# A transformer layer on one core: a store to scratch issued first in SyncE's step, and row maxima turned and split earlier in a unit

**Profiler page.** How to read it: one execution, slowest core, us unless ns; L and a number is a source line. 1 busy time by engine, 2 the same in 40 slices (tenths; PEclk the granted TensorE clock), 3 DMA queues, 4 the chain that set the end, 5 groups by cost and what they waited for, 6 DMA issues and landing times.

```text
span 2452.9 us, 48193 instructions
## 1 busy us (share of the span) xinstructions
PE 2258.4 (92%) x13084; PEld 1192.8 (49%) x13084; DVE 2036.2 (83%) x3982; ACT 1644.1 (67%) x3073; POOL 1391.3 (57%) x1184
## 2 busy tenths in 40 slices
PE   5899999999999999999999999999999999999995
PEld 3445444555455455444455444455545545554443
DVE  5788888889888888888888888888888988997762
ACT  2467767667677676767667777676767776776653
POOL 5336665556665455666555665555666655566224
PEclk8789999999999999999999999999999999999877
DMA  6433455543455543454543355553345554334400
GB/s 152 95 86 95 91 108 115 120 98 90 83 103 120 121 101 89 94 108 103 120 108 91 85 107 103 120 121 90 94 87 104 120 121 109 92 100 79 94 27 22
DMA packets 133559, 243.09 MB, mean 99 GB/s; under 512 B 24848, under 2 KB 79760, under 8 KB 120976
## 3 DMA queue, kind: packets, MB, share of 16 engines
q1 hardware_dynamic: 133264, 239.56, 44.3%
HBM read 136.71 MB, written 83.89 MB: 90 GB/s over the span
## 4 chain that ended last, share of the span: by engine, by line
PE 58%; DVE 12%; issue 10%; DMA 10%; SPq 5%; ACT 3%; DVEq 1%; POOL 1%; ACTq 0%; POOLq 0%
PE d_ps L957 23%; PE st_ps L895 16%; PE pv_ps L927 11%; DMA q_st<-mparts 9%; PE s_ps L913 7%; DVE mx L693 5%; SPq L325 5%; PE d_ps L951 2%; DVE xrT L792 2%; ACT probs L652 1%; ACT parts L585 1%; DVE ynT L719 1%; DVE mparts L706 1%; PE d_ps L943 1%; DVE stats L749 1%
## 5 line engine op out<-in xcount | busy, mean ns | idle before, releaser
L652 ACT ACTIVATE probs<-st_ps 128x512 f32<-128x512 f32 x2048 | 1153.8, 597 | 702.5 <-PE st_ps L895 693.9
L693 DVE TENSOR_REDUCE mx<-s_ps 128x1 f32<-128x512 f32 x2048 | 1341.7, 679 | 327.0 <-PE s_ps L913 321.5
L895 PE MATMUL st_ps<-q_st,k_st 50*128 50x512 f32 x2048 | 820.1, 465 | 96.6 <-DMA q_st<-mparts 47.2
L913 PE MATMUL s_ps<-k_st,q_st 48*128 48x512 f32 x2048 | 865.9, 483 | 46.3 <-DVE mx L693 38.5
L895 PEld LDWEIGHTS st_ps<-q_st,k_st 50*128 50x128 f32 x2048 | 333.6, 190 | 616.2 <-ACT probs L652 324.0
L927 PE MATMUL pv_ps<-probs,v_ext 128*32 128x512 f32 x4096 | 563.9, 623 | 0.0
L913 PEld LDWEIGHTS s_ps<-k_st,q_st 48*128 48x128 f32 x2048 | 352.0, 190 | 127.0 <-DVE mx L693 105.2
L473 POOL TENSOR_TENSOR rs<-ve,mhalf 128x2 f32<-128x2 f32 x128 | 89.7, 701 | 435.9 <-DVE mean L761 435.9
L465 POOL TENSOR_TENSOR f_lo<-yn,f_hi 128x512 fp32r<-128x512 f32 x128 | 164.2, 1293 | 115.5 <-ACT f_hi L620 115.5
L458 POOL TENSOR_TENSOR f_lo<-attnT,f_hi 128x512 fp32r<-128x512 f32 x64 | 86.9, 1358 | 200.4 <-ACT f_hi L608 200.3
L435 POOL TENSOR_TENSOR parts<-parts 128x1024 fp32r<-128x1024 f32 x62 | 147.4, 2377 | 65.8 <-ACT parts L585 65.8
(11 more groups left out here) (118 smaller groups left out, 3962.6 us busy)
## 6 DMA issues: line engine op xcount, KB each, us to landing
parts_scratch<-parts SPq DMA_DIRECT2D x64, 1024.0 KB, 5.1
q_st<-parts_scratch SPq DMA_DIRECT2D x128, 256.0 KB, 6.4
k_st<-parts_scratch SPq DMA_DIRECT2D x128, 256.0 KB, 7.4
xn<-in_L_attn_x_dram SPq DMA_DIRECT2D x32, 512.0 KB, 5.9
q_st<-parts_scratch SPq DMA_DIRECT2D x128, 128.0 KB, 7.8
k_st<-parts_scratch SPq DMA_DIRECT2D x128, 128.0 KB, 8.1
attnT<-attn SPq DMA_DIRECT2D x512, 32.0 KB, 2.0
y<-in_L_attn_x_dram SPq DMA_DIRECT2D x32, 512.0 KB, 8.9
```

The lines of the kernel that those rows point to most:

```text
L652: nc.scalar.activation(probs[:, u % SLOTS, j, :], st_ps[:, n % 2, :], ACT.Exp, scale=float(D) ** -0.5).then_inc(exp_done, 1)
L693: nc.vector.tensor_reduce(mx[:, col:col + 1], s_ps[:, n % 2, :], AX.X, ALU.max).then_inc(max_done, 1)
L895: nc.tensor.matmul(st_ps[:, n % 2, :], k_st[par][row:row + SROWS + MROWS, slot, c * P:(c + 1) * P], q_st[par][row:row + SROWS + MROWS, slo ...
L913: nc.tensor.matmul(s_ps[:, n % 2, :], q_st[at][row:row + SROWS, slot, qc * P:(qc + 1) * P], k_st[at][row:row + SROWS, slot, :], start=True ...
```

**Timings so far.**

| what | value |
|---|---|
| time, median of 3 runs | 2461.25 us (2447.2 to 2461.93) |
| time of the profiled execution | 2454.73 us |
| its span | 2452.9 us |
| TensorE matmuls busy | 2258.4 us, 92% |
| VectorE busy | 2036.2 us, 83% |
| ScalarE busy | 1644.1 us, 67% |
| GpSimd busy | 1391.3 us, 57% |
| mean granted TensorE clock | 0.952 |
| chain that ended last: DMA `q_st<-mparts` | 9% |
| chain that ended last: SyncE at the line that issues it | 5% |

**Task.**

```python
# attention, 16 heads of 16 channels
xn = layernorm(x)
q, k, v = rope(xn @ Wq.T), rope(xn @ Wk.T), xn @ Wv.T
att = softmax(einsum('bhqd,bhkd->bhqk', q, k) / sqrt(16))
x = x + einsum('bhqk,bhkd->bhqd', att, v).reshape(b, t, 256) @ Wu.T + bu
# channel mix
y = layernorm(x)
y_prev = y shifted by one token, zeros first
xr, xk = mu_r * y + (1 - mu_r) * y_prev, mu_k * y + (1 - mu_k) * y_prev
out = x + sigmoid(xr @ W_r.T) * (square(relu(xk @ W_k.T)) @ W_v.T)
```

**Patch.** SyncE issues the store of the second half of `parts` (k) first in a step, instead of after the store of the output; and the load of the next `x` goes ahead of the copy of group 2's maxima. TensorE turns a group's maxima right after the unit's dense piece, instead of at the unit's end. VectorE splits them earlier: group 1 after row maxima (1, 3) and (2, 0) instead of (2, 1) and (2, 2); group 2 at (5, 3) and (6, 0) instead of (6, 0) and (6, 1); group 3 at (9, 2) and (9, 3) instead of (10, 1) and (10, 2); group 0 of the next sequence at (13, 2) and (13, 3) instead of (14, 1) and (14, 2). One shift moves from (9, 3) to (10, 0), and the second statistics of x from (13, 3) and (14, 0) to (14, 1) and (14, 3).

```diff
                         sp.dma_start(scratch[half, t]...
 
+                store_parts(b.plus(1), 1 - par, 1)
                 move_attn(b.plus(-1), 3)
                 move_max(b, 1)
                 store_out()
-                store_parts(b.plus(1), 1 - par, 1)
                 load_stacks(0)
+                load_x()
                 move_max(b, 2)
-                load_x()
                 load_stacks(1)
                 move_attn(b, 0)
                 load_residual()
...
-                          (1, 3): [(normalise, prev, 3, 2)],
-                          (2, 1): [(split_max, b, 1, 0)], (2, 2): [(split_max, b, 1, 1)],
+                          (1, 3): [(normalise, prev, 3, 2), (split_max, b, 1, 0)], (2, 0): [(split_max, b, 1, 1)],
...
-                          (5, 0): [(stats2_of, 0, 0)], (5, 1): [(stats2_of, 0, 1)], (5, 3): [(residual, 1)],
-                          (6, 0): [(split_max, b, 2, 0)], (6, 1): [(split_max, b, 2, 1)],
+                          (5, 0): [(stats2_of, 0, 0)], (5, 1): [(stats2_of, 0, 1)], (5, 3): [(residual, 1), (split_max, b, 2, 0)],
+                          (6, 0): [(split_max, b, 2, 1)],
...
-                          (9, 3): [(shift, 1, 0), (shift, 1, 1)],
-                          (10, 1): [(split_max, b, 3, 0)], (10, 2): [(split_max, b, 3, 1)],
+                          (9, 2): [(split_max, b, 3, 0)], (9, 3): [(split_max, b, 3, 1), (shift, 1, 0)],
+                          (10, 0): [(shift, 1, 1)],
...
-                          (13, 3): [(stats1_of, 1, 0)], (14, 0): [(stats1_of, 1, 1)],
-                          (14, 1): [(split_max, nxt, 0, 0)], (14, 2): [(split_max, nxt, 0, 1)],
+                          (13, 2): [(split_max, nxt, 0, 0)], (13, 3): [(split_max, nxt, 0, 1)],
+                          (14, 1): [(stats1_of, 1, 0)], (14, 3): [(stats1_of, 1, 1)],
...
                         if j == 1:
                             dense(u, 0)
                             dense(u, 1)
+                            if u in MAX_T:
+                                d, g = MAX_T[u]
+                                row_max_T(b.plus(d), g)
                     if u == 0:
                         values(b.plus(-1), 1 - par, UNITS - 1)
                     else:
                         values(b, par, u - 1)
-                    if u in MAX_T:
-                        d, g = MAX_T[u]
-                        row_max_T(b.plus(d), g)
```

More of the change, by code:

```diff
@@ L851, in step @@
                     extras[5, 0] = [(first_rope, 0), (first_rope, 1), (first_low, 0)]
-                    extras[7, 3] = extras.pop((8, 3)) + extras.pop((9, 1)) + extras.pop((13, 3)) + extras.pop((14, 0))
+                    extras[7, 3] = extras.pop((8, 3)) + extras.pop((9, 1)) + extras.pop((14, 1)) + extras.pop((14, 3))
                     extras[8, 0] = [(first_low, 1)]
```

**Outcome.** About level: a run takes 0.41% less time than it did.

The changed kernel takes 2447.95 us (2441.33 to 2457.04, 20 runs), the kernel before 2460.24 us beside it (2447.2 to 2468.47, 20 runs). The ratio is 0.9959, with a 95% interval of 0.9943 to 0.9974: faster by 0.4%, where 2390 us (2.9% less) were forecast. The profiled execution after has a span of 2439.6 us (2452.9 before) and a mean granted clock of 0.957 (0.952 before).

The account below looks back on a forecast made before the run. TensorE, busy 92% of the span, was taken as the bound. 2461 us less 60 of idle time and 25 from clock and weight loads, plus 15 for later statistics, gave 2391 us; predicted 2390 us, range 2325 to 2435 us.

Parts of the forecast that it names:

- Two steps of the sum: The forecast's sum in us: 2461 less 60 of TensorE idle time, less 25 from clock and weight loads, plus 15 lost.
- the price of the later statistics: Statistics of x three slots later delay GpSimd's sums and ScalarE's copy of parts: up to 1 us a step, about 15 us.
- TensorE's waits for the copied maxima: At the scores matmul and its weight load, waits for SyncE's copy into q_st: 123.4 and 47.2 us, largely the same waits.
- The 27.5 us booked as issue: Before the scores matmul, 12 waits averaging 2.3 us, taken as waits for group 0's copied maxima, removable by copying earlier.
- the 75 us: TensorE's true idle time as counted, 47.2 + 27.5 us around the scores matmul, of which 60 us was expected back.
- Earlier maxima for groups 0, 1 and 3: Copies of groups 0 and 3 start some 3 us earlier, removing the wait at the step's start; group 1 gains less.
- About 25 us come back from clock and weight loads: On TensorE, about 25 us gained from the clock and from weight loads that no longer come late.

**Why the prediction was wrong.**

The prediction was that the kernel would go from 2461 to 2390 us (range 2325 to 2435 us); it went to 2447.95 us. The direction held, the size did not. The main cause: SyncE's new order alone makes the kernel 43 us faster (2407.08 us), and the moves that go with the early maxima give most of it back, 41 us by the times and about 30 us by the ratios to the kernel before beside each. Its time beside them was 10 us below the 2460.24 us beside the changed kernel, so the two differ. The give-back comes from a chain: the later statistics hold GpSimd, GpSimd holds ScalarE's copy of `parts`, and that copy stands ahead of the exponential for which TensorE waits at each step's start. With the copy put one slot later, and nothing else, the changed kernel took 2413.22 us. Two steps of the sum failed by it: 27.5 us that belong to the loop's jump back were counted as winnable, and the price of the later statistics was put at 15 us.

- **TensorE's waits for the copied maxima bound the change's reach, and the place of the copy in SyncE's queue mattered most.** Right in the main. The wait fell from 47.2 to 3.5 us, and to 7.3 us with SyncE's order alone, where group 2's copy landed 1.1 instead of 4.8 us after its last issue. But not all of it was TensorE's to win: 12.4 us came back at the same unit as waits for exponentials. The two units in which group 2 is due fell from 19.63 to 16.91 us a pair of steps, 2.7 of the 3.3 us by which that kernel's pair is shorter. With the maxima early but SyncE's old order the wait was 47.6 us, so it came from what stood ahead of the copy in the queue, not from when the maxima were ready.
- **The 27.5 us booked as issue at every second step's start were waits for group 0's copy, to be recovered by splitting it earlier.** Wrong. They are the loop's jump back: in the kernel before, with 6 turns instead of 13, there were 5 of them (11.7 us) instead of 12, and it took 2423.3 us. With the maxima early and the exponentials freed, they were still 12 (29.1 us). The clue was in the row: 12 waits, and 13 turns of two steps. The prediction counted these 27.5 us into the 75 us from which it expected 60 us back; in fact TensorE's idle time went from 194.5 to 196.3 us.
- **Earlier maxima for groups 0, 1 and 3 save time of their own.** Not seen in any run. The weight load's wait for the copy was 61.3 us with SyncE's order alone and 13.7 us with the maxima early and the copy later, yet the former took 2407.08 us and the latter 2413.22 us. Late weight loads of this kind were counted as time to win; that many of them overlap a running matmul is the likely reason that they were not.
- **About 25 us come back from clock and weight loads.** Right for SyncE's part, too much for the whole. With SyncE's order alone the mean granted clock rose from 0.952 to 0.962, and TensorE's busy time fell by 23.4 us. In the changed kernel the clock was 0.957, and the busy time fell by 15.1 us.
- **The later statistics lengthen GpSimd's chain into ScalarE's copy, by 15 us in all.** The mechanism was right, and this term was mis-sized. ScalarE's wait grew from 14.3 to 44.7 us (the 14.3 us are one wait, in the program's first steps), and TensorE's waits at the steps' starts grew by 20.4 us. With the copy one slot later, the time fell by 35 us, or by 25 us by the ratios. The delay itself was forecast well, as up to 1 us a step: TensorE's wait at a step's start grew from 0.45 to 1.48 us. The sum was not, as 15 us is half a microsecond for each of some 30 steps. And the copy of 1.06 us already stood ahead of the exponential, so the later copy also won the 0.45 us of before.
- **What was not forecast:** TensorE's wait for row maxima grew by 10.8 us, 4.6 us of it with SyncE's order alone.

That the price lay in the placing of the statistics is shown from the other side: back at their old slots the step's start was cured (12.28 us a pair against 13.82), but the time stayed at 2447.26 us, since behind the split of the maxima they ran into a GpSimd instruction and cost 2.06 us a pair there. With the statistics ahead of the split the kernel took 2429.22 us. None of the three places tried for them was free; moving the copy on ScalarE was the cheaper way out.

Some 6 us between the kernel with the copy later and SyncE's order alone are left open; the gap would be wider if the later copy were given to both, since its 7.6 us were there before the change, and that was not run. Left open too is which of SyncE's two moves brought the 43 us, and how the fall in TensorE's busy time divides between clock and modelled matmul ends.

**What to carry to other kernels.**

When a change has a part that moves transfers and a part that moves computation, time them alone: here one was worth 43 us and the other took 30 to 41 us of it back, and together they looked like a small gain. Time them beside one another: here the same kernel measured 10 us apart on two occasions. Before you count a wait as winnable, match its number of occurrences with something in the program: as many as the loop's turns less one points to the loop rather than to a transfer, and a run with fewer turns tells. And when an operation is moved later in one engine's list, follow its chain to the next engine where a bulk operation stands ahead of one that TensorE waits for; there it may be enough to swap those two instructions and leave the wait as it is.

**What the hardware showed that was not expected.**

The jump back of a loop is not free for TensorE. It stood 2.3 us on average at the end of each turn (27.5 us in 12 waits), and a turn less was worth about 4 us of the kernel's time (29 us for 7 turns). The clock is part of that price. In the kernel before, the granted clock was 1.00 in 1235.40 to 1239.50 us, TensorE stood for 2.29 us, and in 1242.90 to 1249.80 us the clock was 0.52, so nearly all of it at the lower level, 1.2 GHz instead of 2.4; the first matmul took 0.79 instead of 0.50 us. The clock fell to the lower level behind each of the 12 stands. The Trainium skill (Runtime: NRT & Kernel Launch, section "Instruction fetch mechanics") says that a taken branch breaks the sequential prefetch of instructions and stalls the engine while the target is fetched, if the target is not in the two pages held; the runs agree with a stall at the jump, and do not show what it consists of.

A VectorE instruction on 128x2 numbers took 1.09 us instead of 0.17 us when it began under a 1.28 us GpSimd instruction, and ended with it to within 0.03 us; the second of the two BATCH_NORM_AGGREGATE before it ran under the same GpSimd instruction and was not held (0.23 us for both). Moved by less than a unit, the operation on 128x2 numbers was free. The Trainium skill (SBUF — State Buffer, section "SBUF: two separate sides") says that VectorE and GpSimd share a port pair under an exclusive lock, held for the whole instruction by whoever starts first, where the VectorE instruction runs in a 2-port mode or has two inputs in SBUF. The trace agrees that the later one waits for the end of the earlier one; in which mode the instruction ran it does not show.

A store of 1 MB issued directly behind another did not hurt: the median time from issue to landing of these stores went from 5.1 to 5.5 us.
